# Turning the int8-valued activations with a transposing DMA instead of TensorE, and regrouping the matmuls around it

**Profile.** How to read it: one execution, slowest core, us unless ns; L and a number is a source line. 1 busy time by engine, 2 the same in 40 slices (tenths; PEclk the granted TensorE clock), 3 DMA queues, 4 the chain that set the end, 5 groups by cost and what they waited for, 6 DMA issues and landing times. The chain is left out here.

```text
span 1413.5 us, 25837 instructions
## 1 busy us (share of the span) xinstructions
PE 1384.5 (98%) x8415; PEld 1192.7 (84%) x8415; DVE 935.0 (66%) x2399; ACT 940.8 (67%) x2072; POOL 517.2 (37%) x323
## 2 busy tenths in 40 slices
PE   8999988999999999999999999999989999999998
PEld 8989867999999999999999999998867676776775
DVE  5312047667777777777777777766367677776775
ACT  4566658888888888888888888887533334343332
POOL 0033324433233322332223332234544455645551
PEclk9999999999999999999999999999999999999999
DMA  7767823334433444334344344335443322233211
GB/s 236 224 190 203 226 58 94 90 108 123 128 121 117 118 132 126 110 113 133 108 130 118 116 124 128 106 89 169 129 146 90 76 61 68 60 98 75 60 31 42
DMA packets 172436, 165.05 MB, mean 117 GB/s; under 512 B 81408, under 2 KB 146960, under 8 KB 170512
## 3 DMA queue, kind: packets, MB, share of 16 engines
q1 hardware_dynamic: 165392, 150.82, 38.5%
q10 hardware_dynamic: 6912, 12.59, 2.7%
HBM read 123.44 MB, written 33.01 MB: 111 GB/s over the span
## 5 line engine op out<-in xcount | busy, mean ns | idle before, releaser
L759 POOL TENSOR_TENSOR rk_sp<-ms_sp,neg_half 76x10 f32<-76x10 f32 (+1 forms) x128 | 238.0, 1876 | 567.8 <-DMA ms_sp<-ms 567.8
L1148 DVE CUSTOM_DVE_ANT_0 sc<-psS,rk 100x361 f32<-100x361 f32 x256 | 136.4, 533 | 96.5 <-PE psS L832 70.6
L972 ACT ACTIVATE pr<-ex,ri 100x361 f32<-100x361 f32 x256 | 153.6, 600 | 63.5 <-DVE ri L1138 63.5
L965 ACT ACTIVATE ex<-sc,nb,rq_all 100x361 f32<-100x361 f32 x256 | 175.9, 687 | 7.9 <-DVE nb L1157 7.9
L860 PE MATMUL psZ<-pT_hi,cK_hi 120*128 120x400 f32 (+1 forms) x384 | 133.4, 348 | 0.0
L860 PE MATMUL psZ<-pT_hi,cK_lo 120*128 120x400 f32 (+1 forms) x384 | 132.4, 345 | 0.0
L860 PE MATMUL psZ<-pT_lo,cK_hi 120*128 120x400 f32 (+1 forms) x384 | 132.3, 345 | 0.0
L845 PEld LDWEIGHTS psP<-ident,pr 100*120 100x120 f32 (+1 forms) x768 | 80.2, 165 | 43.7 <-issue 35.3
L832 PE MATMUL psS<-ring_hi,q_hi 128*100 128x362 f32 x256 | 96.9, 379 | 4.8 <-DVE mx L1148 4.8
L845 PE MATMUL psP<-ident,pr 100*120 100x100 f32 (+1 forms) x768 | 96.5, 261 | 4.2 <-ACT pr L972 4.2
L1130 DVE TENSOR_TENSOR pT_lo<-psP,pT_hi 121x600 fp32r<-121x600 f32 x128 | 99.0, 773 | 1.5 <-ACT pT_hi L996 1.5
(11 more groups left out here) (283 smaller groups left out, 3949.9 us busy)
## 6 DMA issues: line engine op xcount, KB each, us to landing
rk<-rk_dram SPq DMA_DIRECT2D x64, 564.1 KB
q_dram<-q_out SPq DMA_DIRECT2D x64, 200.0 KB, 4.6
q_in<-q_dram SPq DMA_DIRECT2D x64, 200.0 KB, 5.1
o_dram<-o SPq DMA_DIRECT2D x64, 200.0 KB, 5.3
stage<-in_w_ff SPq DMA_DIRECT2D x12, 1024.0 KB, 6.6
w_in<-in_w_ff ACTq DMA_DIRECT2D x48, 256.0 KB, 2.4
o_in<-o_dram SPq DMA_DIRECT2D x12, 1024.0 KB, 5.9
cT_in<-in_ctxT SPq DMA_DIRECT2D x15, 361.0 KB, 5.4
```

The source lines that it names most:

```text
L759: nc.gpsimd.tensor_tensor(rk_sp[:, cols], ms_sp[:, cols], neg_half[0:HG * SKR, :].to_broadcast([HG * SKR, n]), op=ALU.pow).then_inc(g_rk, 1)
L965: nc.scalar.activation(ex[:, h % 2, :], sc[:, h % 2, :], ACT.Exp, bias=nb[:, h % 2:h % 2 + 1], scale=factor(n), accum_out=rs[:, h % 2:h % ...
L972: nc.scalar.activation(pr[:, h, :], ex[:, h % 2, :], ACT.Copy, scale=ri[:, h % 2:h % 2 + 1]).then_inc(a_pr, 1)
L1148: nc.vector.tensor_tensor_reduce(out=sc[:, h % 2, :], in0=psS[0:SQ, 0:SK], in1=rk[:, u % 2, h, :], scale=1.0, scalar=-3.0e38, op0=ALU.mult ...
```

**Starting point.**

| what | value |
|---|---|
| median of three runs | 1414.84 us |
| the profiled execution, its time / its span | 1415.28 us / 1413.5 us |
| granted TensorE clock, mean | 0.995 of full speed |
| TensorE busy over the span | 1384.5 us (98%) |
| one step of the feed-forward pipeline (start of `q1_T` to the next) | 29.20 us (1181.77 to 1210.97 us) |
| `q1_T` in it: start of the four transposes to start of the second matmul behind, less one matmul interval of 0.23 us | 1210.97 to 1211.50 us: 0.30 us |
| end of `rotate_in` to `q1_T`, twelve matmuls of `out_proj` | 1208.21 to 1210.97 us |
| 27 matmuls of `out_proj` at that interval (2.76 us / 12) | 6.2 us |
| transposing DMA of half of `q2` (128 x 1024), issue to landing, median | 3.2 us (3.1 to 4.0) |
| load of `o_in` (1 MB), issue to landing, median | 5.9 us |

**Task.**

```python
def h_bitlinear(x, w):
    xq = act_quant(fwht(x))     # Hadamard rotation, then 8-bit integers per token
    wq = weight_quant(w)        # ternary weights
    return jnp.einsum('bsh,oh->bso', xq, wq)

gate = h_bitlinear(hidden_states, w_gate)      # 512 -> 2048
up = h_bitlinear(hidden_states, w_up)          # 512 -> 2048
return h_bitlinear(jax.nn.silu(gate) * up, w_down)   # 2048 -> 512

# the whole
x = x + xattn(layernorm(x), ctx)               # ends in out @ Wo, 16 heads of 128
x = x + ffn(layernorm(x))
```

**Modification.**

- Tiles 1 to 11 no longer run `q1_T` and `copy_q1T`. The sync engine issues one transposing DMA from `q1` to `q1T` (`turn_q1`) instead; `gate_up` waits for it. Tiles 0 and 12 stay as they were.
- `AHEAD` goes from 6 to 9: nine heads instead of six of the output projection of tile i+3 run at the end of a step, seven instead of ten behind `gate_up`.
- The first half of `down` runs ahead of `hidden_T(0)` and `hidden_T(1)`, the second half stays behind them.
- Two semaphore increments of GpSimd in `move_residuals` go, and waits are renumbered to fit.

```diff
-        AHEAD, FIRST = 6, 10
+        AHEAD, FIRST = 9, 10
...
+        def by_transfer(t):
+
+            return 0 < t < TILES - 1
...
+            def turn_q1(t):
+
+                sp.wait_ge(v_q[0], t + 1)
+                sp.wait_ge(p_gu, t * NB)
+                sp.dma_start_transpose(q1T[:], q1[:]).then_inc(d_q1T, 16)
...
             def step(i):
+                if by_transfer(i + 1):
+                    turn_q1(i + 1)
                 turn_q2(i)
...
             def q1_T(t):
+                if by_transfer(t):
+                    return
                 pe.wait_ge(v_q[0], t + 1)
...
             def gate_up(t, j):
 
-                if j == 0:
-                    pe.wait_ge(a_q1T, t + 1)
+                if j == 0 and by_transfer(t):
+                    pe.wait_ge(d_q1T, t * 16)
+                elif j == 0:
+                    pe.wait_ge(a_q1T, 1)
...
                 if n < 2:
-                    pe.wait_ge(a_q1T, t + 1)
+                    pe.wait_ge(a_q1T, 1)
+                    if due(t):
+                        pe.wait_ge(v_hT, t * NB)
...
                 if real(i + 2):
                     out_proj(i + 2, range(FIRST if isinstance(i, int) and i == -1 else AHEAD, H))
+                if real(i):
+                    down(i, 0, front)
                 if real(i + 1):
                     hidden_T(i + 1, 0)
                     hidden_T(i + 1, 1)
                 if real(i):
-                    down(i, 0, front)
                     down(i, 1, front)
...
             def copy_q1T(t):
-                act.wait_ge(p_q1T, t + 1)
+                if by_transfer(t):
+                    return
+                act.wait_ge(p_q1T, 2 if t else 1)
...
             def ints1(t):
                 dve.wait_ge(a_mag[0], t + 1)
-                if due(t):
-                    dve.wait_ge(p_q1T, t)
+                if t > 0:
+                    dve.wait_ge(p_q1T, 1)
+                if t > 1:
+                    dve.wait_ge(d_q1T, (t - 1) * 16)
                 to_int(q1[:], mag1[:], v_q[0])
```

More of the change, by code:

```diff
@@ L69, in build @@
         d_wo = [sem(f"d_wo{i}") for i in range(5)]
-        passed = {e: sem(e + "_passed") for e in ("sp", "act", "dve", "pe", "pool")}
+        passed = {e: sem(e + "_passed") for e in ("sp", "act", "dve", "pe")}
         ident = sbt(top, "ident", [P, P])
@@ L1246, in feed_forward @@
         d_q2T = [s("d3_q2T0"), s("d3_q2T1")]
+        d_q1T = s("d3_q1T")
         d_had, v_had, d_wt, v_ident, g_zero = s("d3_had"), s("v3_had"), s("d3_wt"), s("v3_ident"), s("g3_zero")
@@ L1262, in feed_forward @@
         NO, OH = 4, H // 4
-        AHEAD, FIRST = 6, 10
-        sp_passed, pool_passed, pe_passed, dve_passed = (passed[e] for e in ("sp", "pool", "pe", "dve"))
+        AHEAD, FIRST = 9, 10
+        sp_passed, pe_passed, dve_passed = (passed[e] for e in ("sp", "pe", "dve"))
         block = ctx.enter_context(nc.Block())
@@ L1380, in move_residuals @@
                 pool.wait_ge(v_x1, min(t + 3, TILES) if isinstance(t, int) else t + 3)
-                apart(pool, pool_passed)
                 nc.gpsimd.tensor_copy(x1[:, 0, :], x1[:, 1, :]).then_inc(g_old, 1)
                 pool.wait_ge(g_old, (t + 2) * 2 + 1)
-                apart(pool, pool_passed)
                 nc.gpsimd.tensor_copy(x1[:, 1, :], x1[:, 2, :]).then_inc(g_old, 1)
@@ L1493, in gate_up_halves @@
                 if j == 0:
-                    pe.wait_ge(a_q1T, t + 1)
+                    pe.wait_ge(a_q1T, 2)
                 pe.wait_ge(a_mag[1], 2 * t - 1 + j)
```

**Estimate beforehand.** The prediction took TensorE, without idle time in the feed-forward pipeline, and what it waits for as the bound. Waits of 13.9 us less 3.3 us saved gave 1425.4 us, with some transfer delay 1426 us, range 1416 to 1437.

**Effect.** Slower: a run takes 0.86% more time than it did.

The changed kernel takes 1427.6 us (median of 6 runs, 1425.64 to 1429.14) against 1415.32 us for the kernel before on the same chip: ratio 1.0086, 95% interval 1.0076 to 1.0096. It is slower by 12.3 us.

What follows compares the result with a forecast made beforehand.

Steps and rivals of the forecast that it cites:

- The wait on the hidden rotation: Before rotate_hidden(1): TensorE arrives 2.15 us earlier to 0.89 us of slack, waits 1.26 us per tile, 13.9 us in eleven.
- The moved half of the down projection: Ahead of the rotation of hidden: this half of down stays ahead of it, so doesn't replace the cover there; no size given.
- What leaving TensorE saves: Four q1 transposes per tile and the slower matmul behind them go from TensorE: 0.30 us a tile, 3.3 us over eleven.
- The transfer: Before gate_up: q1's turn just fits alone at 3.2 us, but may queue behind o's load, costing up to 1 us per tile.
- The sum: Whole kernel: 13.9 us of waits against 3.3 us saved, 10.6 us slower, 1425.4 us; the transfer lifts it to 1426 us.
- The way to a faster kernel that the prediction named: DVE and POOL chain shortens with TensorE, slack absorbs 2.15 us, transfer lands in time: 1411.5 us; chance of faster 0.14.

**Why the prediction was right.**

**The main cause.** Moving three heads of the output projection from behind `gate_up` to behind `rotate_in` took 2.12 us of TensorE work from a place where it covered a chain on VectorE and GpSimd with 0.9 us of slack. TensorE now waits 1.05 us for that chain in each of eleven steps. With that regrouping alone, and q1 still transposed on TensorE, the kernel took 1431.63 us against 1418.45, 13.2 us more (about 2.6 us of it a wait for q1 that the changed kernel doesn't have); the whole change cost 12.3 us. With one head put back and the load of o moved away, the loss was gone (ratio 1.0009, interval 0.9998 to 1.0021).

**The wait on the hidden rotation.** The prediction said that the operand of the second rotation of hidden has a time fixed by `gate_up`, that TensorE would come 2.15 us earlier to 0.89 us of slack, and would wait 1.26 us a step in one or two pieces. It waits 1.05 us, in two: 0.31 us ahead of the transposes of hidden, 0.74 us ahead of the second rotation. The prediction had the chain hung on `gate_up` and not on the output projection, and that was not quite so. Its time from the end of `gate_up` fell from 11.92 to 11.68 us, as the residual and its statistics had waited for the end of the projection and follow sooner now. Over eleven steps the wait is 11.6 us instead of 13.9.

**The moved half of the down projection.** The prediction said that it stays ahead of the rotation of hidden and so gives no cover there. That is right for the second rotation, but the half does cover the wait ahead of the first transposes: with the heads moved and `down` left where it was, the kernel took 1444.65 us against 1418.45, 26.2 us more.

**What leaving TensorE saves.** The prediction put it at 0.30 us a tile, 3.3 us in all, the price of the four transposes and the slower matmul behind them. With the load of o issued behind the turns no turn is waited for, and a step takes 29.83 us, which is 0.42 us less than 29.20 + 1.05 us, or 4.6 us in eleven. Not all of it is the transposes: with the heads moved alone, the stretch from `rotate_in` to `gate_up` grew by only 2.03 us for the 2.12 us taken away elsewhere, so the nine matmuls cost 0.09 us less in their new place. The prediction priced them alike in both. The last 0.03 us are open.

**The transfer.** The prediction said that a turn of 3.2 us just fits, that it may queue behind the load of 1 MB, and put half a microsecond on some tiles. A turn of half the size lands in 2.4 us when alone, and in 3.3 to 4.7 us in the nine tiles where the load is issued 3.6 to 4.2 us ahead of it. In these nine it landed 1.1 to 1.2 us after the load did. That made the stretch in front of `gate_up` longer than the 6.15 us of a turn without wait by 4.4 us in all, 1.4 us of it in one tile. With the load issued behind the turns the kernel took 1424.16 against 1418.45 us, only 5.7 us more. The term was named rightly but entered with 0.6 us. The Trainium skill, page DMA: Bandwidth & Descriptors, section Queues, rings and completion order, has each DMA engine take the descriptors of a queue in the order of its ring; the traces agree, as no turn landed before a load that was issued ahead of it.

**The sum.** -4.6 + 11.6 + 4.4 = 11.4 us, against 11.1 us between the first `gate_up` and the end in the two traces (the stretch behind the last `gate_up` is 0.3 us shorter); the forecast had -3.3 + 13.9 + 0.6 (the step from the sum, 1425.4, to 1426). The terms' errors, -1.3, -2.3 and +3.8 us, cancel, so that 1426 us comes so close to the 1427.6 measured is in part luck. The way to a faster kernel that the prediction named, a chain that moves with TensorE, didn't happen: the chain gave 0.24 us of the 2.12.

**Why the change didn't win in this form.** The turn of q1 alone, with the matmuls in the old order, took 1432.88 against 1418.45 us: q1 is ready 2.7 us after `rotate_in` and its turn takes at least 2.4 us, together 5.1 us, while the old order has 4.15 us of projection between `rotate_in` and `gate_up`. Each head moved to cover the turn uncovers the hidden rotation by 0.7 us. With eight heads and the load out of the way the two needs are nearly met, and the step is 29.12 us against 29.20: the 3.3 us at stake are spent on what is left of the waits. Seven heads with the load out of the way, and the old order with it, were not run.

**What to carry to other kernels.**

- When filler work is moved to hide a new latency, ask what it hid where it stood: take the ready time of every operand behind the old place and compare its slack with what is moved. Here 2.12 us were moved out of 0.9 us of slack, eleven times.
- A page with TensorE 98% busy doesn't mean that the other engines have room. A chain across two of them can be 0.9 us from the limit in each step, and only the start of each operand's producer against its consumer shows it.
- A short, latency-critical transfer belongs ahead of a long load on the same queue. With the 1 MB load issued behind it no wait for that load appeared, and the loss was 5.7 us instead of 12.3.

**What the runs showed of the hardware.**

- A transposing DMA of 128 x 512 two-byte elements within SBUF landed in 2.4 us when no load was under way, one of 128 x 1024 in 3.2 us (median). SyncE's issue took 1.20 and 1.25 us of it, so halving the size hardly shortened the issue.
- Issued 3.6 to 4.5 us behind a load of 1 MB on the same queue, with a store between the two, the smaller one landed 1.1 to 1.2 us after the load in 26 of 27 cases (three kernels), and so took 2.4 to 4.7 us.
- TensorE's granted clock fell after short waits, and not each time. With the three heads moved alone, TensorE waited 1.83 us for its operand in each of two steps compared here. Each row has a stretch in us, its length, TensorE's busy time and matmuls, the granted clock as a share of full speed, the DMA share and GB/s. The first step is followed by the second:

```profile
1213.00:1214.00 1.00, 0.47 (x4) 1.00 0.00 0
1214.00:1215.00 1.00, 1.00 (x7) 0.55 0.00 0
1215.00:1216.00 1.00, 1.00 (x3) 0.50 0.57 154
1216.00:1217.00 1.00, 1.00 (x4) 0.50 0.29 109
1217.00:1218.00 1.00, 1.00 (x5) 0.74 0.00 0
1218.00:1219.00 1.00, 1.00 (x7) 1.00 0.07 16
...
1181.00:1182.00 1.00, 0.00 (x0) 1.00 0.00 0
1182.00:1183.00 1.00, 0.62 (x6) 1.00 0.00 0
1183.00:1184.00 1.00, 1.00 (x9) 1.00 0.00 0
```

  In the first the clock went to half, 1.2 GHz of 2.4, and the 16 matmuls of `down` took 4.62 instead of 3.26 us. It was so in three of eleven steps. With the transfer alone two of eleven `gate_up` took 8.54 instead of 6.86 us, behind waits for q1T, and the granted clock in them was 0.50. So a wait can cost about as much again as it lasts. The Trainium skill, page TensorE: Matmul & The Clock Gate, Part 1, has the same two levels for an idle and a busy array; the trace agrees on them. What decides whether the clock falls after such a wait was not settled.
